# One of a chunk's 25 gathers replaced by single-row fetches and by column copies from an SBUF table

### Which function is being tuned?

```python
h = jnp.maximum(_layernorm(x, axis=-1), 0.0)
out = jnp.concatenate([h[src], edge_attr], axis=1)          # 400000 x 128
out = jax.nn.selu(out @ W1a + b1a) @ W1b + b1b              # per edge
summed = jax.ops.segment_sum(out, dst, num_segments=12500)
counts = jax.ops.segment_sum(jnp.ones(...), dst, num_segments=12500)
mean = summed / jnp.maximum(counts, 1.0)[:, None]
g = jnp.concatenate([h, mean, u[batch]], axis=1)
return x + jax.nn.selu(g @ W2a + b2a) @ W2b + b2b
```

### What was edited?

In each chunk but the first two, tile 4 of group 4 has no indirect DMA. Its 128 edges are filled in two other ways, each ahead of its use:

- Edges 0 to 47: SyncE reads 48 row numbers into registers, 16 at a time, and issues one DMA for each row of the table into `G`.
- Edges 48 to 127: the table of normalised nodes is also kept in SBUF, transposed, two nodes to a column (`pairs`, 128 x 6250). VectorE copies 48 columns by a register into PSUM, and multiplies them by a mask that leaves the right half; ScalarE copies 32 columns by a register with the same mask. A matmul of these columns (`cols`) by `W1a[0:64]` twice over (`W_dup`) accumulates on the tile's edge product. Where `cols` or `G` has no entry it holds zeros.

In the normalising stage, ScalarE writes the transposes straight into `pairs`, in which the columns of a write lie 50 elements apart. VectorE works out the column number and the half of every such edge once, and SyncE stores and reloads these lists. SyncE's order in a chunk is changed too: edge features and nodes come before the wait for the last gather, not after it.

```diff
+LEFT_TILES = ((4, 4),)
+ROWS = 48
+DVE_COLS = range(48, 96)
+DVE_TURNS = (8, 8, 8, 8, 16)
+ACT_TURNS = (8, 8, 8, 0, 8)
...
+            def load_lists(c, par):
+                sp.dma_start(pair[par][:, :], pair_dram[bass.ds(c, 1), :]).then_inc(list_in[par], 16)
+                for j in range(2):
+                    sp.dma_start(half[j * D:(j + 1) * D, par, :], half_dram[j, bass.ds(c, 1), :].broadcast_to((D, LEFT))
+                                 ).then_inc(list_in[par], 16)
...
+            def fetch_rows(par):
+                s = par * CG + LEFT_TILES[-1][0]
+                t = LEFT_TILES[-1][1]
+                for r0 in range(0, ROWS, 16):
+                    _, listed = nc.values_load_multi_w_load_instructions(
+                        row[par][0:1, r0:r0 + 16], [mybir.EngineType.SP], min_val=0, max_val=NODES - 1,
+                        skip_runtime_bounds_check_because="src holds rows of x")
+                    for r, value in enumerate(listed):
+                        sp.dma_start(G[r0 + r:r0 + r + 1, s, t * D:(t + 1) * D], P_dram[bass.ds(value, 1), :]
+                                     ).then_inc(row_in[par], 16)
...
-                if next_idx:
-                    if waits:
-
-                        sp.wait_ge(g_in[(1 - par) * CG + CG - 1], n * (16 * GT))
-                    load_idx(c + 1, 1 - par)
                 sp.wait_ge(z_ok, (c - 1) * CG)
                 load_edges(c, par)
                 if waits:
                     sp.wait_ge(nd.o, c - 2)
                 load_nodes(c - 2, par, hx_in[par])
+                if next_lists:
+                    if waits:
+                        sp.wait_ge(dve_cols, c - 2)
+                        sp.wait_ge(act_cols, c - 2)
+                        sp.sem_inc(rows_step, 1)
+                    load_lists(c + 1, 1 - par)
+                if next_idx:
+                    if waits:
+                        sp.wait_ge(g_in[(1 - par) * CG + CG - 1], n * (16 * LAST_GATHERS))
+                        sp.sem_inc(rows_step, 1)
+                    load_idx(c + 1, 1 - par)
+                sp.wait_ge(row_list_in[par], lists * 16)
+                sp.sem_inc(rows_step, 1)
+                if waits:
+                    sp.wait_ge(zg_ok, c * CG + (LEFT_TILES[-1][0] + 1 - RING))
+                    sp.sem_inc(rows_step, 1)
+                fetch_rows(par)
+                if next_rows:
+                    load_row_list(c + 2, par)
...
                     for t in range(GT):
-                        gather(G[:, s, t * D:(t + 1) * D], P_dram, par, q * GT + t, g_in[s])
+                        if (q, t) not in LEFT_TILES:
+                            gather(G[:, s, t * D:(t + 1) * D], P_dram, par, q * GT + t, g_in[s])
...
+            def fill(par, q):                      # ScalarE
...
+                    for e, value in zip(range(e0, e0 + n), listed):
+                        last = nc.scalar.mul(cols[:, par, e:e + 1], pairs[:, bass.ds(value, 1)], half[:, par, e:e + 1])
...
                 nc.scalar.activation(E[:, slot, :], Z[:, slot, :], ACT.Exp, bias=ln_alpha[:, :])
                 nc.scalar.activation(relu_ps(slot), Z[:, slot, :], ACT.Relu).then_inc(er_ok, 1)
+                if fills:
+                    fill(1 - par, q)
...
+            def fill(par, q):                      # VectorE
...
+                    for e, value in zip(range(e0, e0 + n), listed):
+                        k = e - DVE_COLS[0]
+                        last = nc.vector.tensor_reduce(out=cols_ps[:, k:k + 1], in_=pairs[:, bass.ds(value, 1)], op=ALU.add,
+                                                       axis=AX.X)
...
                 nc.vector.tensor_tensor(Z[:, slot, :], rows, z_ps(slot), ALU.add).then_inc(zg_ok, 1)
+                if fills:
+                    fill(1 - par, q)
                 dve.wait_ge(er_ok, c * CG + (q + 1))
...
+                    if offloaded and (q, t) in LEFT_TILES:
+                        if (q, t) == LEFT_TILES[0]:
+                            pe.wait_ge(dve_cols, c - 1)
+                            pe.wait_ge(act_cols, c - 1)
+                            pe.sem_inc(cols_step, 1)
+                        k0 = LEFT_TILES.index((q, t)) * TILE
+                        last = mm(z_ps(slot)[:, t * D:(t + 1) * D], cols[:, par, k0:k0 + TILE], W_dup[:, :],
+                                  start=False, stop=True)
```

More of the change, by code:

```diff
@@ L65, with build @@
 NODE_Y = 128
+LEFT_TILES = ((4, 4),)
+LEFT = len(LEFT_TILES) * TILE
+ROWS = 48
+ROWS_AT = LEFT - TILE
+DVE_COLS = range(48, 96)
+ACT_COLS = [e for e in range(LEFT) if e not in DVE_COLS and e not in range(ROWS_AT, ROWS_AT + ROWS)]
+DVE_TURNS = (8, 8, 8, 8, 16)
+ACT_TURNS = (8, 8, 8, 0, 8)
+assert sum(DVE_TURNS) == len(DVE_COLS) and sum(ACT_TURNS) == len(ACT_COLS)
+U16 = mybir.dt.uint16
+ROUND = 8388608.0
 M = NODES // CHUNKS
+GATHERS = [GT - sum(g == q for g, _ in LEFT_TILES) for q in range(CG)]
+LAST_GATHERS = GATHERS[CG - 1]
 assert M * CHUNKS == NODES and M <= 128
-def build(nc, x, src_t, dst_t, dst_first, edge_t, u0, W1a, b1a, W1bT, b1b, W2a, b2a, W2b, b2b, out):
+def build(nc, x, src_t, src_left, dst_t, dst_first, edge_t, u0, W1a, b1a, W1bT, b1b, W2a, b2a, W2b, b2b, out):
     P_dram = nc.dram_tensor("message_table", (NODES, D), F32, kind="Internal").ap()
+    pair_dram = nc.dram_tensor("pair_of", (CHUNKS, LEFT), U16, kind="Internal").ap()
+    half_dram = nc.dram_tensor("half_of", (2, CHUNKS, LEFT), F32, kind="Internal").ap()
     h_dram = nc.dram_tensor("normed", (NODES, D), F32, kind="Internal").ap()
@@ L84, in build @@
         sq = sb("sq", [128, 2, LT, D])
-        P_st = sb("P_st", [NP, 2, LT, D])
+        G = sb("G", [128, RING, GT * D])
+        P_st = G[:, :, :].rearrange("p s d -> p (s d)")[0:NP, 0:2 * LT * D].rearrange("p (b t d) -> p b t d", b=2, d=D)
+        pairs = sb("pairs", [128, NODES // 2])
         hT = sb("hT", [128, 2, QT // 2 * 128])
@@ L98, in build @@
         hot = sb("hot", [128, CG, GT, WIN])
-        iota_i = sb("iota_i", [128, WIDE], I32)
-        iota = sb("iota", [128, WIDE])
+        iota_i = sb("iota_i", [128, WIN], I32)
+        W_dup = sb("W_dup", [128, D])
+        cols = sb("cols", [128, 2, LEFT])
+        half = sb("half", [128, 2, LEFT])
+        pair = [sb(f"pair{b}", [1, LEFT], U16) for b in range(2)]
+        row = [sb(f"row{b}", [1, ROWS], U16) for b in range(2)]
         mid = sb("mid", [128, 1])
@@ L136, in build @@
         far = x_sb[:, 0:TILES]
+        iota = x_sb[:, TILES + GROUPS:TILES + GROUPS + WIDE]
+        wide_i = x_sb[:, TILES + GROUPS + WIDE:TILES + GROUPS + 2 * WIDE].bitcast(I32)
+        left = hot[0:CHUNKS, 0:2, :, :].rearrange("p q t w -> p (q t w)")[:, 0:LEFT // 2].bitcast(U16)
+        pair_of = hot[0:CHUNKS, 2:4, :, :].rearrange("p q t w -> p (q t w)")[:, 0:LEFT // 2].bitcast(U16)
+        whole = Z[0:CHUNKS, 0, 0:LEFT]
+        odd = Z[0:CHUNKS, 1, 0:LEFT]
+        even = E[0:CHUNKS, 0, 0:LEFT]
         late_mask = x_sb[:, TILES:TILES + GROUPS]
@@ L155, in build @@
         iota_ps = ps[:, 5, 0:WIN]
+        cols_ps = ps[:, 5, BANK - len(DVE_COLS):BANK]
         due_ps = ps[:, 5, WIN + 2 * LT:WIN + 2 * LT + CHUNKS]
@@ L200, in build @@
         far_ok = sem("far_ok")
+        left_in = sem("left_in")
+        left_ok = sem("left_ok")
+        left_out = sem("left_out")
+        list_in = [sem(f"list_in{b}") for b in range(2)]
+        row_list_in = [sem(f"row_list_in{b}") for b in range(2)]
+        row_in = [sem(f"row_in{b}") for b in range(2)]
+        rows_step = sem("rows_step")
+        blank_ok = sem("blank_ok")
+        cols_step = sem("cols_step")
+        dve_filled = sem("dve_filled")
+        dve_cols = sem("dve_cols")
+        act_cols = sem("act_cols")
         mask_ok = sem("mask_ok")
@@ L254, in build, with runs @@
         h_v = h_dram.rearrange("(p t) d -> p (t d)", t=NT)
-        N_W = 11 * 16
+        N_W = 13 * 16
         PARTS = ((0, SPLIT), (SPLIT, NP))
+        def runs(wanted):
+            found = []
+            for e in wanted:
+                if found and found[-1][0] + found[-1][1] == e and found[-1][1] < 16:
+                    found[-1][1] += 1
+                else:
+                    found.append([e, 1])
+            return found
         ln_cols = [slice(sum(LN_TILES[:k]) * D, sum(LN_TILES[:k + 1]) * D) for k in range(LCHUNKS)]
@@ L269, in build, with pair_cols @@
         CLEARS = 6
+        def pair_cols(k, t0, nt):
+            first = (sum(LN_TILES[:k]) + t0) // 2
+            return pairs[:, :].rearrange("q (p t) -> q t p", t=NT // 2)[:, first:first + nt // 2, :]
         def load_x(eng, chunks):
@@ L290, in load_nodes, with load_row_list @@
                     sp.dma_start(hx[:, par, j, :], t[bass.ds(m * M, M), :]).then_inc(signal, 16)
-            for c in range(RAW):
-                load_idx(c, c)
+            def load_lists(c, par):
[3 more added lines that the diff above has]
+                                 ).then_inc(list_in[par], 16)
+            def load_row_list(c, par):
```

(165 more changed lines are left out.)

1 line of the change is left out of this document (removed).

### Where does the old version spend its time?

The page is one execution under the profiler, slowest core; times in us unless marked ns, Lnnn a source line. Parts: engine busy times, 40 slices in busy tenths (PEclk is TensorE's granted clock), DMA queues, the critical chain, the costliest instruction groups (busy, mean ns, idle before and its releaser), DMA issues.

```text
span 3925.3 us, 49055 instructions
## 1 busy us (share of the span) xinstructions
PE 2294.0 (58%) x13733; PEld 2220.8 (57%) x13733; DVE 1136.9 (29%) x3460; ACT 698.7 (18%) x1852; POOL 2949.6 (75%) x3133
## 2 busy tenths in 40 slices
PE   5856555555565555555555556555555555555555
PEld 5855555555555555555555555555555555555554
DVE  6422222222222222222322222222222222222222
ACT  5211111111111111111111111111111111111111
POOL 7777777777777777777777777777777777777775
PEclk8555555555555555555555555555555555555555
DMA  6332222232222223222222322222232222223222
GB/s 162 69 58 54 54 54 54 54 61 57 54 54 54 54 54 61 56 54 54 54 54 54 62 56 54 54 54 54 54 62 55 54 54 54 54 54 62 56 54 42
DMA packets 172671, 228.08 MB, mean 58 GB/s; under 512 B 112523, under 2 KB 112523, under 8 KB 164526
## 3 DMA queue, kind: packets, MB, share of 16 engines
q0 software_dynamic: 100000, 102.60, 14.4%
q1 hardware_dynamic: 58596, 121.06, 14.3%
q10 hardware_dynamic: 14058, 4.23, 0.9%
HBM read 218.05 MB, written 9.60 MB: 58 GB/s over the span
## 4 chain that ended last, share of the span: by engine, by line
POOL 72%; issue 24%; PE 1%; POOLq 1%; ACT 0%; DVE 0%; DMA 0%; DVEq 0%; ACTq 0%
POOL G L371 71%; POOL raw L371 1%; POOLq L393 1%; PE ps L901 0%; POOLq L394 0%; PE ps L888 0%; PE ps L855 0%; POOLq L401 0%; ACT acc L464 0%; DMA raw<-x,idx 0%; PE ps L866 0%; DVE raw L622 0%; ACT x_sb L538 0%; DMA G<-message_table,idx 0%; DMA idx<-src_t 0%
## 5 line engine op out<-in xcount | busy, mean ns | idle before, releaser
L371 POOL DMA_INDIRECT G<-message_table,idx x3075 | 2901.3, 944 | 937.2 <-issue 936.9
L901 PE MATMUL ps<-W_edge,ea 65*128 65x64 f32 x6250 | 1456.0, 420 | 1186.5 <-DMA ea<-edge_t 1185.6
L901 PEld LDWEIGHTS ps<-W_edge,ea 65*128 65x128 f32 x6250 | 1396.5, 331 | 1208.5 <-issue 1207.9
L888 PE MATMUL ps<-hot,S 128*65 128x32 f32 x6250 | 796.7, 295 | 379.7 <-DVE S L706 379.0
L888 PEld LDWEIGHTS ps<-hot,S 128*65 128x65 f32 x6250 | 751.3, 230 | 424.7 <-DVE S L706 424.5
L501 ACT ACTIVATE E<-Z,ln_alpha 128x320 f32<-128x320 f32 x625 | 350.8, 561 | 3175.0 <-DVE Z L704 3175.0
L704 DVE TENSOR_TENSOR Z<-G,ps 128x320 f32<-128x320 f32 x615 | 299.9, 488 | 1844.6 <-DMA G<-message_table,idx 1063.4
L706 DVE SCALAR_TENSOR_TENSOR S<-E,ps 128x320 f32<-128x320 f32 x625 | 304.9, 488 | 607.0 <-ACT ps L502 607.0
L502 ACT ACTIVATE ps<-Z 128x320 f32<-128x320 f32 x625 | 263.1, 421 | 0.0
L697 DVE TENSOR_TENSOR hot<-ps,dstl 128x160 f32<-128x160 f32 x625 | 201.2, 322 | 29.5 <-issue 25.5
L689 DVE TENSOR_TENSOR acc<-acc,ps 65x32 f32 x625 | 114.8, 184 | 227.5 <-issue 225.8
(11 more groups left out here) (88 smaller groups left out, 515.0 us busy)
## 6 DMA issues: line engine op xcount, KB each, us to landing
ea<-edge_t SPq DMA_DIRECT2D x125, 800.0 KB, 6.6
G<-message_table,idx POOLq DMA_INDIRECT x3075, 2.4
hx<-normed SPq DMA_DIRECT2D x125, 25.0 KB
hx<-x SPq DMA_DIRECT2D x125, 25.0 KB
out<-o_st ACTq DMA_DIRECT2D x125, 25.0 KB
idx<-src_t SPq DMA_DIRECT2D x125, 12.5 KB, 1.8
dstl<-dst_t SPq DMA_DIRECT2D x1, 1562.5 KB, 13.9
x_sb<-x SPq DMA_DIRECT2D x2, 672.0 KB
```

What stands on the lines that cost most here:

```text
L371: pool.indirect_dma_start(dst_rows, None, table, bass.IndirectOffsetOnAxis(idx[par][:, tile:tile + 1], 0)).then_inc(signal, 16)
L888: last = mm(agg_ps((par + q + 1) % 2), S[:, pq, t, :], hot[:, pq, t, :], start=(t == 0), stop=(t == GT - 1))
L901: last = mm(z_ps(slot)[:, t * D:(t + 1) * D], ea[par][0:D + 1, e0:e0 + TILE], W_edge[:, :], start=True, stop=True)
```

### How fast was the old version?

| | |
|---|---|
| median of 3 runs | 3925.3 us (3925.1 to 3926.89) |
| profiled execution | 3927.14 us, its span 3925.3 us |
| GpSimd (POOL) busy | 2949.6 us, 75% |
| TensorE (PE) busy, granted clock in most slices | 2294.0 us, 58%, about 0.5 |
| VectorE (DVE) busy | 1136.9 us, 29% |
| ScalarE (ACT) busy | 698.7 us, 18% |
| DMA engines busy, q0 (gathers) and q1 (SyncE, ScalarE) | 14.4% and 14.3% |
| chain that ended last | POOL 72%, issue 24% |

### Did it help?

Slower: a run takes 19.2% more time than it did.

The changed kernel takes 4680.5 us (median of 4 runs, 4678.8 to 4683.0) against 3925.2 us for the kernel before on the same chip: ratio 1.192, 95% interval 1.190 to 1.194. It is 755 us slower; predicted were 3777 us, that is 148 us faster. The profiled execution has a span of 4676.9 us.

What follows compares the result with a forecast made beforehand. GpSimd's issuing of gathers, 1.248 us each, was taken to bound the loop. One gather fewer in each of 123 chunks saves 153.6 us and the head adds 5: 3925.3 - 153.6 + 5 = 3777 us, range 3765 to 3885.

Steps and rivals of the forecast that it cites:

- the sum for SyncE's chunk: SyncE's work per chunk: 18.7 us row DMAs, 2 us register loads, 4 us other DMAs and waits; about 25 us.
- The 2 us for the loads: SyncE, each chunk: three register loads of row numbers estimated at 2 us together.
- The row DMAs: SyncE, each chunk: 48 DMAs addressed by a register, starting 0.39 us apart, 18.7 us.
- the floor: GpSimd's gathers pace the loop: 24 x 1.248 = 29.96 us a chunk if no other engine needs more.
- The head: Before the loop: scattered writes into the transposed table, lists and blanks add a few microseconds, taken as 5 us.
- the tightest engine: SyncE, at about 25 us a chunk, was put 5 us under the new period.
- The way to a slower kernel: SyncE's row by register costs 0.55 us, its chunk 32.4 us, the kernel about 4076 us; slower by over 0.2%: 0.19.
- The other DMAs and waits: SyncE, each chunk: eight other DMAs and the waits, estimated at 4 us.
- VectorE's sum: VectorE per chunk: 16.4 us groups, 8.6 us column copies, about 2 us register loads, some hidden; 23 to 27 us.
- VectorE's wait for ScalarE: VectorE, each group: up to 0.96 us of the added work hides in this wait.
- the ring of ten groups: Buffering between chunks: edge features go out some 22 us after a chunk's last gather, and the ring covers a late chunk.

### Why was the prediction wrong?

**The main cause.** SyncE's own instructions became the period of the loop: 37.20 us a chunk, against the 24 x 1.248 = 29.95 us of GpSimd's gathers. The decisive part is the loading of row numbers into registers, 3.51 us for each load of 16 and 10.5 us a chunk. With these loads done twice over, the kernel took 5863.3 us and the chunk 9.62 us more, within 0.2 us the duration of the three added loads (3 x 3.26 us). With the 16 numbers loaded once for the whole run and the 48 row DMAs of each chunk kept (they then fetched other rows, and most of their address arithmetic fell away too), it took 3781.7 us, against 3933.3 us for the kernel before on the same chip, and GpSimd paced it again. A kernel without the loads alone, all else kept, wasn't run; by the measured terms its SyncE would need 37.2 - 10.5 = 26.7 us.

**The step that failed** is a term in the sum for SyncE's chunk: 18.7 us for 48 row DMAs, 2 us for three register loads of 16 and 4 us for the rest, about 25 us in all. The 2 us for the loads were an estimate without a source. The one row that bore on such a load was VectorE's, of a single value (0.36 us of idle time before the small window addition); 2 us for three is as if 16 values cost little more than one. The three loads measured 10.5 us. With 2 us there, SyncE would need 37.2 - 8.5 = 28.7 us, under the period: this one term turned the forecast from 150 us gained to 755 us lost. The traces give the cost by length: on SyncE 0.425 us for one register (measured with only one row fetched a chunk), 3.51 for 16, so (3.51 - 0.425) / 15 = 0.206 us for each further one; on ScalarE 1.73 and on VectorE 1.83 us for eight. The Trainium skill, "Runtime: NRT & Kernel Launch", section "Instruction fetch mechanics", says that a load of registers from HBM costs about 200 ns per register even in bulk. The loads here read SBUF, and the traces agree, with 206 ns for each further register. By the page's figure the three loads would have come to an estimated 9.6 us before anything ran.

**What was right.** The row DMAs: 0.39 us apart were forecast from two DMAs with a register in their address, 0.41 us measured, 20.3 us for the 48 in place of 18.7. That GpSimd's gathers would set the floor: with SyncE's numbers loaded once for the whole run, or with one row fetched a chunk, the chunk took 29.91 and 29.98 us and the kernel 3782 and 3783 us, some 151 us less than the kernel before on the same chip, where 148 were forecast. But VectorE was close behind, with its sequencer 10% and 18% of the chain. The head hardly grew: the first gather from the table starts at 66.03 us, before at 65.74. And SyncE was named as the tightest engine.

**The way to a slower kernel was half right.** The prediction gave a slower kernel a chance of 0.19 and saw its cause in SyncE, but in the DMA issue (0.55 us a row in place of 0.39, 4076 us in all). The issue costs about what was forecast; the loads between the DMAs do the damage.

**Other terms of SyncE's chunk.** The other DMAs and waits were put at 4 us and came to 4.6, plus 1.5 us for something left out: at each turn of its loop, one in two chunks, SyncE stands still for 2.6 us (1578.22 to 1580.80). The instruction queue moved 0.08 MB in the kernel before and 5.0 MB in the changed one. It moved 2.6 MB where SyncE's loads and arithmetic were gone, and 2.5 MB where the column copies of VectorE and ScalarE were. That fits loops that have grown so long that their code is fetched again at each turn, which no run tested by itself. The same page and section of the Trainium skill says that a taken branch out of the window already fetched waits for a fetch of the target; these traces show the pause at the branch and the traffic together, and don't show which instruction waited for which packet.

**VectorE's sum held by luck.** 23 to 27 us were forecast. Columns were put at 0.18 us and take 0.12 (8 in 0.97 us); the register loads were put at 2 us a chunk and take about 10.8 (4 x 1.8 for eights, 3.6 for the one of sixteen), of which some 9 us show as idle time (1.4 to 1.5 us before eight columns, 3.3 before sixteen). Against that, VectorE's wait for ScalarE, 0.96 us a group before, is gone: it waits 9.5 us in the whole run, where it waited 607.0. Where the data are there, a chunk takes 26.8 us (with the numbers loaded only once on SyncE: 1516.93 to 1543.72), and one with its loop's turn about 3 us more (3.4 us of idle time at the turn). That is just under 29.95. In the changed kernel itself it doesn't count: with 2 of the 80 columns copied the time was 4677.9 us, the same.

**How the delay reached everyone.** SyncE does these things in order. Behind the rows of one chunk wait the edge features and the indices of the next: GpSimd waited 913.8 us for `idx`, TensorE 1808.1 us for `ea`, and VectorE 1028.5 us for the rows themselves. The prediction let the ring of ten groups cover a late chunk; it does not cover an engine that is late in every one.

### What carries over to other kernels?

Before work goes to a queue engine because it looks idle, add up its instructions as for a compute engine, and price loads into registers by the register, not by the instruction: 16 of them were 3.5 us here, as long as eight DMA issues. An engine that feeds all others with indices and inputs must stay under the period with room to spare, since its overrun is paid in every chunk. When a cost is to be doubled in an experiment, make sure that the added instruction's result is used, and count it in the trace.

### What did the runs show of the hardware?

- Register loads cost by length: 0.31 us for one register and 1.83 for eight on VectorE; 0.43 for one, 1.91 for eight and 3.51 for 16 on SyncE. A second load of the same 16 words right behind the first took 3.26 us. On SyncE they overlap hardly anything (9.8 us of added loads made the chunk 9.62 us longer); on VectorE some 0.4 us of a load of eight runs beside its arithmetic (1.83 us of load, 1.40 us idle).
- A DMA of one row of 256 bytes with a register in its address occupies SyncE for 0.225 us and follows the last after 0.41 us; with the address computed beforehand, after 0.33 us.
- The changed kernel, with its longer loops, showed instruction traffic (5.0 MB in 611 packets, before 0.08 MB in 10) and a pause of 2.6 us at the turn of SyncE's.
- Fetching 40 rows instead of 48 brought a new pause of 1.17 us per two chunks at a place with nothing to wait for in the profile; its cause is open.
